# The first two row tiles of a ternary feed-forward moved into the last steps of an attention pipeline

## Chip, cores and metric

The kernel runs on one core of one Trainium2 chip. The metric is device time in microseconds (us), the median of the runs. Engines go by the profile's names: PE (TensorE; PEld its weight loads), DVE (VectorE), ACT (ScalarE), POOL (GpSimd), SP (SyncE, here an issuer of DMAs).

## The reference

Four layers act on `x` of 8 batches x 256 rows x 256 columns; each adds a gated cross-attention over 120 context rows a batch and then a gated feed-forward. Layers 1 and 2 have 16-head attentions. What the change touches is the feed-forward of layer 2, the ternary one, on the layer-normed rows:

```python
h = jnp.einsum('btd,hd->bth', x, absmean(W_fc))      # 256 -> 1024, weights in -1, 0, 1
h = jax.nn.gelu(h, approximate=False)
h = layernorm(h, ln_w, ln_b)
return jnp.einsum('bth,dh->btd', h, absmean(W_proj)) # 1024 -> 256
```

## The kernel before

Every engine has its own instruction stream, written out by hand; an engine runs its stream in order, and semaphores (`wait_ge`, `then_inc`) tie the streams together. No planner sets the order.

**The pipeline.** `stream()` runs the two 16-head attentions as one software pipeline over 16 units (unit v is one batch of one layer, `UN` = 16), in steps s = 0 to 17. In step s the engines work on unit s (`scores`, `maxima`), unit s-1 (`turned_scores`, `exps`, `attend`) and unit s-2 (`turn_O`, `normalize`, `turn_back`, `output`, `add_output`). A side line takes unit s-4 through the feed-forward's layer norm: DVE `side_stats` and `side_norm`, PE `side_turn` (transpose into PSUM bank 6), ACT `take_side` (high half in f16), DVE `side_low` (low half in f16; semaphore `f1 lo`). POOL adds the feed-forward's bias row to `x` (`add_bias`, L588) and computes reciprocal roots (`rstd_side`, L583).

**The ternary feed-forward** works on 16 tiles of 128 rows. Tile t goes through these steps, each on one engine:

- PE `tern_hidden(t)`: two halves of 4 matmuls, 128x512 each, into PSUM banks 0 and 1 (even t) or 2 and 3 (odd t).
- ACT `gelu(t)` (L1656): two 128x512 Gelus from those banks into `h2` (two buffers in SBUF); it waits until `weigh(t-2)` and `tern_stats(t-2)` have read their buffer.
- DVE `tern_stats(t)` (L2226, L2228): mean and variance of the 1024 columns.
- POOL `weigh(t)` (L594): `hw = h2 * wrow`, 128x1024, both inputs in SBUF, two buffers; `spread(t)` (L598, L600): reciprocal root, after `tern_stats(t)`.
- PE `tern_turn(t)` (L1302): 8 transposes of `hw` into banks 4 and 5, which have one buffer: each half waits for `tern_low(t-1)`.
- ACT `take_high(t)` (L1411, f16) and DVE `tern_low(t)` (L2233, f16) split the transposes into two f16 halves.
- PE `tern_out(t)`: 16 matmuls 128x256 into bank 7; it waits for `tern_low(t)` and `tern_add(t-1)`.
- DVE `tern_add(t)`: L1730, L1732 (reads bank 7), L1735 (`x += ty * nrs`, both tensor inputs in SBUF).

Tiles 0 and 1 have their `tern_hidden` in pipeline step 17. Then a loop over t follows. The order within one round of it, on each engine:

- PE: `tern_hidden(t)`, `tern_turn(t-1)`, `tern_out(t-2)`
- ACT: `gelu(t)`, `take_high(t-1)`
- DVE: `tern_add(t-3)`, `tern_stats(t)`, `tern_low(t-1)`
- POOL: `weigh(t)`, `spread(t)`

Work of the side line and of the next layer stands between these: on DVE `side_norm(14)` in round 3, `side_stats(15)` in round 4, `side_low(14)` in round 6, `side_norm(15)` (L2203) in round 7, `side_low(15)` in round 10, `first_stats` (L1742) in round 13, `first_rows` (L1757) in round 14; on POOL `rstd_side(15)` after round 5, `add_bias` after rounds 6 and 8, a reciprocal root after round 13; on PE `side_turn` after rounds 4 and 8, and in the last rounds the next layer's `last_z`, `last_keys`, `last_scores`. After the loop come the last attention (`one_gate(3)`, 668 to 726 us) and eight experts (726 us to the end).

Of the kernel before, what the change touches and what calls it, by code (L numbers as in the profile page):

```python
# [13 lines left out]
P = 128  # L14
# [43 lines left out]
def flamingo_kernel(nc, d, out):  # L58
    ctx = ExitStack()
    with ctx:  # L60
# [57 lines left out]


        c = Cut(arena)  # L120
        z = c.take(4 * D, "p (t n) -> p t n", t=4)
        zT = c.take(2 * KC * SQ, "p (u k n) -> p u k n", u=2, k=KC)
        z2 = c.take(4 * D, "p (t n) -> p t n", t=4)
# [547 lines left out]
        def _(pe):  # L671
            def mm(o, l, r, a, b):
                return pe.matmul(o, l, r, start=a, stop=b)  # L673
# [421 lines left out]
            def stream():  # L1095
# [120 lines left out]
                def turn_O(v):  # L1216
                    pe.wait_ge(q["O_sb"], v + 1)
                    for t in range(TB):
                        for g_ in range(4):
                            m = pe.transpose(OW[:, 512 * t + g_ * P:512 * t + (g_ + 1) * P], OP[:, g_, t * P:(t + 1) * P], ident[:, :])  # L1220
                    m.then_inc(q["t_ps"], 1)
# [57 lines left out]
                def tern_rows():  # L1279
# [3 lines left out]
                        m = mm(psum[7][:, a * D:(a + 1) * D], selrow[0:4, a:a + 1].to_broadcast([4, P]), bQ[0:4, :], True, True)  # L1283
                    m.then_inc(su["trow_ps"], 1)

                def tern_hidden(t):
                    pe.wait_ge(f1["lo"], t // 2 + 1)
                    if t >= 2:
                        pe.wait_ge(f2["h_sb"], 2 * t - 2)
                    for j in range(2):  # L1290
                        for k in range(KC):
                            for a in range(2):
                                m = mm(psum[2 * (t % 2) + j][:, :], zTs[:, a, k, t * P:(t + 1) * P], wf[:, k, j * 512:(j + 1) * 512],
                                       k == 0 and a == 0, k == KC - 1 and a == 1)
                        m.then_inc(f2["h_ps"], 1)

                def tern_turn(t):
                    pe.wait_ge(f2["hw"], t + 1)
# [28 lines left out]
                for s in range(UN + 2):  # L1327
                    now, new, old, past = s < UN, s + 1 < UN, 1 <= s <= UN, 2 <= s
                    free, spectrum, late = s >= 4, 4 <= s < NB + 4, s >= NB + 4 and new
                    if now:  # L1330
                        scores(s, 0)
                    if old:
                        turn_max(s - 1)
                    if free and not late:
                        side_turn(s - 4)
                    elif new:
                        turn_z(s + 1)
                    if s == 1:
                        values(1)
                    if past:  # L1340
                        attend(s - 2, 1)
                    if new and (free or s == 0):
                        keys(s + 1)
                    if s == 0:
                        tern_rows()
                    if s == UN + 1:
                        tern_hidden(0)
                    if old:
                        turned_scores(s - 1, 0)
                    if 1 <= s < 4:  # L1350
                        queries(s + 1)
                    if past:
                        turn_O(s - 2)
                    if spectrum:
                        turn_z(s + 1)
                    if late:
                        queries(s + 1)
                    if spectrum:
                        spectral(s - 4)
                    if s == UN + 1:  # L1360
                        tern_hidden(1)
                    if now:
                        scores(s, 1)
                    if spectrum or s == 0:
                        queries(s + 1)
                    elif new and not free:
                        keys(s + 1)
                    if late:
                        side_turn(s - 4)
                    if old:  # L1370
                        attend(s - 1, 0)
                    if past:
                        turn_back(s - 2)
                    if old:
                        turned_scores(s - 1, 1)
                    if past and not free:
                        output(s - 2)
                    if new and s:
                        values(s + 1)
                    if free:  # L1380
                        output(s - 2)
                tern_turn(0)
                for t in range(2, NT + 2):
                    if t < NT:
                        tern_hidden(t)
                    if t - 1 < NT:
                        tern_turn(t - 1)
                    if t == NT - 1:
                        last_z(0)
                    elif t == NT:  # L1390
                        last_keys(0)
                    elif t == NT + 1:
                        last_keys(1)
                        last_scores(0)
                    tern_out(t - 2)
                    if t == 4:
                        side_turn(UN - 2)
                    elif t == 8:
                        side_turn(UN - 1)
# [9 lines left out]
        def _(act):  # L1409
# [176 lines left out]
            def stream():  # L1586
# [57 lines left out]
                def take_side(j):  # L1644
                    act.wait_ge(f1["zT_ps"], j + 1)
                    k = j - NB
                    copy(zST if j < NB else zTs[:, 0, :, k * SQ:(k + 1) * SQ], psum[6].rearrange("p (k n) -> p k n", k=KC))\
                        .then_inc(f1["zT_sb"], 1)

                def gelu(t):  # L1650
                    if t >= 2:
                        act.wait_ge(f2["hw"], t - 1)
                        act.wait_ge(f2["st2"], t - 1)
                    for j in range(2):
                        act.wait_ge(f2["h_ps"], 2 * t + j + 1)
                        nc.scalar.activation(h2[:, t % 2, j * 512:(j + 1) * 512], psum[2 * (t % 2) + j][:, :], ACT.Gelu)\  # L1656
                            .then_inc(f2["h_sb"], 1)

                def take_high(t):
                    if t >= 2:  # L1660
# [10 lines left out]
                for s in range(UN + 2):  # L1671
                    new, old, past = s + 1 < UN, 1 <= s <= UN, 2 <= s
                    free, spectrum, late = s >= 4, 4 <= s < NB + 4, s >= NB + 4 and new
                    if old:
                        take_max(s - 1)
                    if free and not late:
                        take_side(s - 4)
                    elif new:
                        take_z(s + 1)
                    if past:  # L1680
                        take_O(s - 2)
                    if new and (free or s == 0):
                        take_keys(s + 1)
                    if s == UN + 1:
                        gelu(0)
                        gelu(1)
                    if old:
                        exps(s - 1, 0)
                    if spectrum:
                        take_z(s + 1)  # L1690
                    if new:
                        take_queries(s + 1)
                    if late:
                        take_side(s - 4)
                    if past and not free:
                        take_back(s - 2)
                    if 1 <= s < 4:
                        take_keys(s + 1)
                    if past and free:
                        take_back(s - 2)  # L1700
                    if old:
                        exps(s - 1, 1)
                take_high(0)
# [20 lines left out]
        def _(v):  # L1724
# [392 lines left out]
            def stream():  # L2117
# [99 lines left out]
                def add_spectral(j):  # L2217
                    v.wait_ge(f1["y_ps"], j + 1)
                    xt = x[:, 2 * j:2 * j + 2, :].rearrange("p t n -> p (t n)")
                    V.tensor_tensor(xt, psum[7], xt, ALU.add).then_inc(f1["x"], 1)  # L2220

                def tern_stats(t):
                    n = t % 4
                    for j in range(2):
                        v.wait_ge(f2["h_sb"], 2 * t + j + 1)
                        V.bn_stats(st[:, 2 * (t % 2) + j, :], h2[:, t % 2, j * 512:(j + 1) * 512])  # L2226
                    v.drain()
                    V.bn_aggr(mx[:, n, 0:2], st[:, 2 * (t % 2):2 * (t % 2) + 2, :]).then_inc(f2["st2"], 1)  # L2228
# [18 lines left out]
                for s in range(UN + 2):  # L2247
# [5 lines left out]
                        V.tensor_scalar(bQ, psum[7][:, D:2 * D], tg[:, 6:7], None, ALU.mult).then_inc(su["trow_sb"], 1)  # L2253
                    if s == 1:
                        take_values(1)
                    if s >= UN - 1:
                        side_low(s - 4)
                    if s + 2 < UN:
                        norm_batch(s + 2)
# [3 lines left out]
                        side_stats(s - 3)  # L2263
                    if s >= 2:
                        normalize(s - 2)
                    if 4 <= s < NB + 4:
                        add_spectral(s - 4)
                    if s < UN:
                        maxima(s, 1)
                    if NB + 4 <= s < UN - 1:  # L2270
                        side_low(s - 4)
                    if s + 2 < UN:
# [6 lines left out]
                        tern_stats(0)  # L2279
                    if s >= 2:  # L2280
                        add_output(s - 2)
                tern_low(0)
                tern_stats(1)
                tern_low(1)
# [105 lines left out]
```

## Time and profile before

| what | us |
|---|---|
| median of 3 runs | 860.87 |
| the runs | 856.32, 861.07, 860.87 |
| the profiled execution | 857.71 |
| its span in the trace | 856.0 |
| busy in the span: PE, DVE, ACT, POOL | 826.2, 460.6, 332.8, 218.6 |

The profile is of one execution. Its times of day are microseconds from the span's start; the profiled execution is 1.7 us longer than the span. A row's duration is that of one instruction, or from the first start to the last end of a merged run of equal ones (x8 means eight). Neighbours on an engine overlap by some hundredths up to a tenth of a microsecond, so that the step of a stream is read from start to start.

### The profile page before, as it was taken

How to read it: one execution, taken by the hardware profiler on the slowest of the kernel's cores; microseconds unless marked ns; L12 is line 12 of the kernel's file. 1: busy time of each engine (PE TensorE's matmuls, PEld its weight loads, DVE VectorE, ACT ScalarE, POOL GpSimd, SP SyncE). 2: the span in 40 equal slices, each digit the busy share in tenths (PEclk: the TensorE clock that was granted, in tenths of full speed). 3: DMA queues.
4: the chain of work that ended last, by engine and by line, in shares of the span. 5: the costliest groups of instructions: out<-in, count | busy, mean ns of one | idle time of the engine just before them, and what ended most of it. 6: DMA issues, size and time to landing. Idle time of an engine off the chain costs nothing.

```text
span 856.0 us, 15295 instructions
## 1 busy us (share of the span) xinstructions
PE 826.2 (97%) x5862; PEld 642.9 (75%) x5870; DVE 460.6 (54%) x1245; ACT 332.8 (39%) x642; POOL 218.6 (26%) x248
## 2 busy tenths in 40 slices
PE   8999999999999998999999999988999998999996
PEld 7885675688888886677777777756777777888885
DVE  3774875500132327687778777765998887100000
ACT  3345112213222224564556455646455444321211
POOL 1211333021334310010002201113776224321212
PEclk9999999999999999999999999999999999999998
DMA  7143901035555347000000000000000012454541
GB/s 248 27 148 98 323 2 53 26 108 215 171 197 174 117 127 286 1 2 2 2 2 1 2 2 2 2 1 2 1 1 2 26 38 90 147 197 134 190 137 23
DMA packets 35427, 71.14 MB, mean 83 GB/s; under 512 B 10642, under 2 KB 25370, under 8 KB 30491
## 3 DMA queue, kind: packets, MB, share of 16 engines
q1 hardware_dynamic: 28489, 60.46, 19.9%
q0 software_dynamic: 6144, 8.31, 5.0%
q10 hardware_dynamic: 722, 1.39, 0.4%
q8 instruction: 47, 0.77, 0.4%
q14 instruction: 25, 0.20, 0.1%
HBM read 55.50 MB, written 14.80 MB: 82 GB/s over the span
## 4 chain that ended last, share of the span: by engine, by line
PE 86%; DVE 7%; DVEq 2%; issue 1%; ACT 1%; DMA 1%; ACTq 0%; POOLq 0%; POOL 0%
PE banks L673 78%; DVE small L2163 2%; PE banks L1220 2%; PE banks L1302 1%; PE banks L820 1%; DMA ctxT<-in_ctxT 1%; PE banks L1234 1%; PE banks L1037 1%; ACT arena L1629 1%; PE banks L1258 1%; PE banks L1111 1%; PE banks L769 1%; DVE arena L1757 1%; DVEq L2164 0%; DVE small L1742 0%
## 5 line engine op out<-in xcount | busy, mean ns | idle before, releaser
L673 PE MATMUL banks<-arena 32*120 32x256 f32 (+6 forms) x1848 | 167.8, 375 | 7.5 <-DVE small L2163 4.2
L1411 ACT ACTIVATE arena<-banks 128x512 f32<-128x512 f32 (+4 forms) x183 | 105.5, 597 | 153.0 <-PE banks L1184 32.1
L673 PEld LDWEIGHTS banks<-arena 32*120 32x120 f32 (+5 forms) x1848 | 106.2, 163 | 37.6 <-issue 16.1
L673 PE MATMUL banks<-ffw,arena 128*128 128x256 bf16 (+2 forms) x632 | 116.7, 338 | 0.8 <-DVE x L1735 0.3
L673 PE MATMUL banks<-arena,ew 128*128 128x256 f32 x512 | 113.2, 379 | 0.7 <-ACT arena L1411 0.7
L673 PE MATMUL banks<-ew,arena 128*128 128x256 f32 x512 | 113.3, 379 | 0.0
L673 PEld LDWEIGHTS banks<-arena,ew 128*128 128x128 f32 x512 | 97.2, 190 | 14.3 <-ACT arena L1411 1.1
L673 PEld LDWEIGHTS banks<-ew,arena 128*128 128x128 f32 x512 | 96.2, 190 | 12.5
L673 PEld LDWEIGHTS banks<-ffw,arena 128*128 128x128 f16 (+1 forms) x640 | 84.4, 135 | 24.5 <-issue 3.1
L2163 DVE TENSOR_REDUCE small<-banks 128x16 f32<-128x1920 f32 x32 | 69.0, 2157 | 18.2 <-PE banks L673 18.0
L1629 ACT ACTIVATE arena<-banks,mcol 120x2048 f32<-120x2048 f32 x32 | 63.2, 1974 | 16.2 <-PE banks L673 16.2
L2110 DVE TENSOR_SCALAR arena<-banks,arena 128x256 f32<-128x256 f32 x16 | 7.1, 479 | 110.3 <-PE banks L673 110.3
L578 POOL TENSOR_TENSOR small<-small,mhalf 128x2 f32<-128x2 f32 x16 | 11.1, 693 | 195.4 <-DVE small L2134 195.4
L673 PE MATMUL banks<-arena,ffw 128*128 128x512 f32 x128 | 58.6, 601 | 0.0
L1570 ACT ACTIVATE arena<-banks,b1T 128x256 f32<-128x256 f32 x64 | 26.9, 471 | 77.0 <-PE banks L673 77.0
L1441 ACT ACTIVATE arena<-banks,b1T 128x512 f32<-128x512 f32 x32 | 21.9, 687 | 76.9 <-PE banks L673 76.9
L1572 ACT ACTIVATE arena<-banks 128x256 f32<-128x256 f32 x64 | 21.1, 381 | 78.1 <-PE banks L673 78.1
L456 POOL TENSOR_TENSOR small<-small,mhalf 128x2 f32<-128x2 f32 x31 | 22.7, 731 | 95.7 <-DVE small L1747 95.5
L2079 DVE TENSOR_SCALAR small<-arena,tg 128x2 f32<-128x2 f32 x8 | 1.8, 228 | 82.6 <-PE banks L673 82.6
L543 POOL DMA_INDIRECT arena<-zrow,small x16 | 17.8, 1115 | 101.4 <-DVE arena L2092 55.0
L533 POOL DMA_INDIRECT out<-arena x14 | 21.8, 1559 | 80.4 <-DVE arena L2110 64.8
L673 PEld LDWEIGHTS banks<-arena,ffw 128*128 128x128 f32 x128 | 22.8, 190 | 22.5 <-issue 22.3
(258 smaller groups left out, 1256.5 us busy)
## 6 DMA issues: line engine op xcount, KB each, us to landing
ew<-in_w SPq DMA_DIRECT2D x32, 1024.0 KB, 7.2
xrow<-arena SPq DMA_DIRECT2D x1, 2064.0 KB, 22.2
zrow<-arena SPq DMA_DIRECT2D x8, 256.0 KB, 2.2
ffw<-in_shared SPq DMA_DIRECT2D x2, 1024.0 KB, 6.7
acc<-x SPq DMA_DIRECT2D x4, 512.0 KB, 3.5
ffw<-in_tern SPq DMA_DIRECT2D x2, 1024.0 KB, 7.9
out<-x SPq DMA_DIRECT2D x8, 256.0 KB, 2.0
arena<-xrow SPq DMA_DIRECT2D x7, 258.0 KB, 4.3
```

What stands on the lines that cost most here:

```text
L456: g.tensor_tensor(rstd[:, 2 * a:2 * a + 2], ve[:, 2 * a:2 * a + 2], mhalf[:, 0:2], ALU.pow).then_inc(q["rstd"], 1)
L533: g.indirect_dma_start(to, bass.IndirectOffsetOnAxis(ap=at(e, j), axis=0), eout[:, e % 2, j, :], None, compute_op=ALU.add, **kw).then_inc( ...
L543: g.indirect_dma_start(G[:, u, j, 0:ROW], None, zrow, bass.IndirectOffsetOnAxis(ap=idx[:, TB * e + j:TB * e + j + 1], axis=0))\
L578: g.tensor_tensor(rstd[:, 2 * u:2 * u + 2], ve[:, 2 * u:2 * u + 2], mhalf[:, 0:2], ALU.pow)\
L673: return pe.matmul(o, l, r, start=a, stop=b)
L1220: m = pe.transpose(OW[:, 512 * t + g_ * P:512 * t + (g_ + 1) * P], OP[:, g_, t * P:(t + 1) * P], ident[:, :])
L1411: return nc.scalar.activation(o, i_, ACT.Copy)
L1441: nc.scalar.activation(hT[:, m_, :], psum[m_ % 4][:, :], ACT.Gelu_apprx_tanh, bias=b1T[:, E * MC + m_:E * MC + m_ + 1]).then_inc(sh["h_sb" ...
L1570: m = nc.scalar.activation(heT[:, u, m_, :], src, ACT.Gelu_apprx_tanh, bias=b1T[:, n * MC + m_:n * MC + m_ + 1])
L1572: m = nc.scalar.activation(heT[:, u, m_, :], src, ACT.Relu)
L1629: nc.scalar.activation(PT[0:SK, c].rearrange("p h n -> p (h n)"), SC[0:SK, :], ACT.Exp, bias=mcol[0:SK, L - 1, k:k + 1]).then_inc(q["p_exp ...
L2163: V.tensor_reduce(nmx[:, t, :], s, AX.X, ALU.max, negate=True).then_inc(q["max"], 1)
```

## The change

The hidden rows of tiles 0 and 1 are computed earlier, in steps 15 and 16 of the pipeline, in four halves (`first_hidden(0)` to `(3)`), all into PSUM bank 6. DVE copies each half, as raw f32, into 2048 columns at the start of the arena (`hraw`, where `z` and `zT` lay), by `take_hidden`. `gelu(0)` and `gelu(1)` read from there, not from PSUM. In step 17 PE computes tiles 2 and 3 in place of 0 and 1, and in the loop `tern_hidden(t + 2)` stands at the end of round t, behind `tern_out(t-2)`, in place of `tern_hidden(t)` at its front. Since bank 6 is taken, `side_turn(12)`, `take_side(12)` and `side_low(12)` move to later places in step 16. No DMA is added, removed or moved. In the diff, the hunks are those of PE, then ACT, then DVE.

```diff
+        hraw = arena[:, 0:2 * HID].rearrange("p (u n) -> p u n", u=2)
...
                 def tern_hidden(t):
                     pe.wait_ge(f1["lo"], t // 2 + 1)
-                    if t >= 2:
+                    if t >= 4:
                         pe.wait_ge(f2["h_sb"], 2 * t - 2)
                     for j in range(2):
...
+                        half_hidden(psum[2 * (t % 2) + j][:, :], t, j).then_inc(f2["h_ps"], 1)
+
+                def first_hidden(n):
+                    if n == 0:
+                        pe.wait_ge(f1["lo"], NB - 4)
+                    pe.wait_ge(su["trow_sb"], 2 + n)
+                    half_hidden(psum[6][:, :], n // 2, n % 2).then_inc(su["trow_ps"], 1)
...
                     if free and not late:
-                        side_turn(s - 4)
+                        if s != UN:
+                            side_turn(s - 4)
...
                     if s == UN + 1:
-                        tern_hidden(0)
+                        tern_hidden(2)
...
                     if past:
                         turn_O(s - 2)
+                    if s == UN - 1:
+                        first_hidden(0)
+                    elif s == UN:
+                        first_hidden(3)
...
                     if s == UN + 1:
-                        tern_hidden(1)
+                        tern_hidden(3)
...
                     if past:
                         turn_back(s - 2)
+                    if s == UN - 1:
+                        first_hidden(1)
+                    elif s == UN:
+                        pe.wait_ge(su["trow_sb"], 6)
+                        side_turn(s - 4)
                     if old:
                         turned_scores(s - 1, 1)
...
                     if free:
                         output(s - 2)
+                    if s == UN - 1:
+                        first_hidden(2)
                 tern_turn(0)
                 for t in range(2, NT + 2):
-                    if t < NT:
-                        tern_hidden(t)
                     if t - 1 < NT:
                         tern_turn(t - 1)
...
                     tern_out(t - 2)
+                    if t + 2 < NT:
+                        tern_hidden(t + 2)
...
                     for j in range(2):
-                        act.wait_ge(f2["h_ps"], 2 * t + j + 1)
-                        nc.scalar.activation(h2[:, t % 2, j * 512:(j + 1) * 512], psum[2 * (t % 2) + j][:, :], ACT.Gelu)\
-                            .then_inc(f2["h_sb"], 1)
+                        if t < 2:
+                            act.wait_ge(su["trow_sb"], 3 + 2 * t + j)
+                            src = hraw[:, t, j * 512:(j + 1) * 512]
+                        else:
+                            act.wait_ge(f2["h_ps"], 2 * t + j - 3)
+                            src = psum[2 * (t % 2) + j][:, :]
+                        nc.scalar.activation(h2[:, t % 2, j * 512:(j + 1) * 512], src, ACT.Gelu).then_inc(f2["h_sb"], 1)
...
+                    if s == UN:
+                        take_side(s - 4)
                     if old:
                         exps(s - 1, 1)
...
+                def take_hidden(n):
+                    v.wait_ge(su["trow_ps"], 3 + n)
+                    V.tensor_copy(hraw[:, n // 2, (n % 2) * 512:(n % 2 + 1) * 512], psum[6][:, :]).then_inc(su["trow_sb"], 1)
...
-                    if s >= UN - 1:
+                    if s >= UN - 1 and s != UN:
                         side_low(s - 4)
...
                     if s >= 2:
                         normalize(s - 2)
+                    if s == UN - 1:
+                        take_hidden(0)
+                    elif s == UN:
+                        take_hidden(3)
+                        side_low(s - 4)
...
                     if s < UN:
                         maxima(s, 1)
+                    if s == UN - 1:
+                        take_hidden(1)
...
                     if s >= 2:
                         add_output(s - 2)
+                    if s == UN - 1:
+                        take_hidden(2)
```

## Rows read from the trace of the kernel before

**Rows 1.** The page's chain that ended last, by engine.
```profile
PE 86%; DVE 7%; DVEq 2%; issue 1%; ACT 1%; DMA 1%; ACTq 0%; POOLq 0%; POOL 0%
```

**Rows 2.** Busy time by stretch: stretch, length, PE, PEld, DVE, ACT, POOL (instructions), clock.
```profile
561.00:576.00 15.00, 11.70 (x149) 7.60 (x147) 10.03 (x18) 6.54 (x6) 1.80 (x2) 1.00 0.00 1
576.00:586.20 10.20, 8.79 (x107) 6.14 (x108) 3.56 (x10) 6.31 (x6) 1.79 (x2) 1.00 0.01 2
...
608.00:642.00 34.00, 33.79 (x249) 25.40 (x252) 32.13 (x73) 16.64 (x31) 24.11 (x27) 1.00 0.00 1
```

**Rows 3.** Timeline of PE, steps 15 and 16: start, length, instructions, [idle before].
```profile
568.40 0.38 PE L673 MATMUL banks<-browT,ones 3*128 3x480 bf16 x4 [1.04 <-ACT arena L1629]
...
571.88 0.71 PE L673 MATMUL banks<-arena 32*120 32x256 f32 x8 [0.70 <-DVE small L2163]
...
576.10 0.27 PE L1184 MATMUL banks<-identb,arena 128*128 128x128 bf16 x2 [0.94 <-DVE x L2185]
576.23 0.63 PE L1258 MATMUL banks<-ident,arena 128*128 128x128 f32 x4
...
581.48 1.07 PE L673 MATMUL banks<-arena 120*32 120x256 f32 x16 [1.31 <-DVE arena L2179]
```

**Rows 4.** Timeline of DVE, end of step 16: a 128x512 operation that reads PSUM.
```profile
586.38 0.75 DVE L2185 SCALAR_TENSOR_TENSOR x<-banks,tg,x 128x512 f32<-128x512 f32 x1 [4.41 <-PE banks L673]
```

**Rows 5.** Timeline of PE in the loop: an out, a hidden, and turns.
```profile
607.83 1.91 PE L673 MATMUL banks<-ffw,arena 128*128 128x256 bf16 x16 [0.28 <-DVE x L1735]
...
610.00 1.89 PE L673 MATMUL banks<-ffw,arena 128*128 128x512 bf16 x8
611.73 1.04 PE L1302 MATMUL banks<-ident,arena 128*128 128x128 f32 x8
...
638.42 1.04 PE L1302 MATMUL banks<-ident,arena 128*128 128x128 f32 x8
...
642.76 1.04 PE L1302 MATMUL banks<-ident,arena 128*128 128x128 f32 x8
```

**Rows 6.** Timeline of ACT in the loop: second half of a Gelu, the high copies behind it.
```profile
642.96 0.60 ACT L1656 ACTIVATE arena<-banks 128x512 f32<-128x512 f32 x1 [0.18 <-PE banks L673]
643.46 1.08 ACT L1411 ACTIVATE arena<-banks 128x512 f16<-128x512 f32 x2
```

**Rows 7.** Timeline of POOL in the loop: weighings, a root, the two bias rows.
```profile
604.14 1.99 POOL L594 TENSOR_TENSOR arena<-arena 128x1024 f32<-128x1024 f32 x1
...
606.51 0.56 POOL L600 TENSOR_TENSOR small<-small,mhalf 128x1 f32<-128x1 f32 x1
607.39 2.15 POOL L594 TENSOR_TENSOR arena<-arena 128x1024 f32<-128x1024 f32 x1 [0.32 <-ACT arena L1656]
...
619.95 1.10 POOL L588 TENSOR_TENSOR x<-x,arena 128x512 f32<-128x512 f32 x1
...
628.68 1.09 POOL L588 TENSOR_TENSOR x<-x,arena 128x512 f32<-128x512 f32 x1
```

**Rows 8.** Timeline of DVE in the loop: adds, stats, a side norm.
```profile
605.66 0.95 DVE L2203 TENSOR_SCALAR arena<-x,small,arena 128x256 f32<-128x256 f32 x2
...
607.20 0.48 DVE L1735 SCALAR_TENSOR_TENSOR x<-arena,small,x 128x256 f32<-128x256 f32 x1
...
620.35 0.97 DVE L1735 SCALAR_TENSOR_TENSOR x<-arena,small,x 128x256 f32<-128x256 f32 x1
...
625.18 0.48 DVE L1735 SCALAR_TENSOR_TENSOR x<-arena,small,x 128x256 f32<-128x256 f32 x1
625.59 1.28 DVE L2226 BATCH_NORM_STATS2 small<-arena 128x6 f32<-128x512 f32 x2
626.94 0.21 DVE L2228 BATCH_NORM_AGGREGATE small<-small 128x2 f32<-128x12 f32 x1
...
628.88 1.17 DVE L1735 SCALAR_TENSOR_TENSOR x<-arena,small,x 128x256 f32<-128x256 f32 x1
...
656.21 0.48 DVE L1735 SCALAR_TENSOR_TENSOR x<-arena,small,x 128x256 f32<-128x256 f32 x1
```

More of the change, by code:

```diff
@@ L1284, in tern_rows, with half_hidden @@
                     m.then_inc(su["trow_ps"], 1)
+                def half_hidden(bank, t, j):
+                    for k in range(KC):
+                        for a in range(2):
+                            m = mm(bank, zTs[:, a, k, t * P:(t + 1) * P], wf[:, k, j * 512:(j + 1) * 512],
+                                   k == 0 and a == 0, k == KC - 1 and a == 1)
+                    return m
                 def tern_hidden(t):
                     pe.wait_ge(f1["lo"], t // 2 + 1)
-                    if t >= 2:
+                    if t >= 4:
                         pe.wait_ge(f2["h_sb"], 2 * t - 2)
                     for j in range(2):
[L1291 to L1295, printed above, removed]
+                        half_hidden(psum[2 * (t % 2) + j][:, :], t, j).then_inc(f2["h_ps"], 1)
[4 more added lines that the diff above has]
+                    half_hidden(psum[6][:, :], n // 2, n % 2).then_inc(su["trow_ps"], 1)
                 def tern_turn(t):
@@ L1676, in stream @@
                     if free and not late:
-                        take_side(s - 4)
+                        if s != UN:
+                            take_side(s - 4)
                     elif new:
@@ L1700, in stream @@
                         take_back(s - 2)
+                    if s == UN:
+                        take_side(s - 4)
                     if old:
```

## The prediction, before the result was known

> **What bounds the kernel now.** I read the page's chain of waits first: PE carries most of it [rows 1], so a matmul taken off PE can count. Then busy time by stretch. In the loop of the ternary feed-forward PE works 33.79 of 34 us, but DVE works 32.13: a second engine stands right behind the first [rows 2]. In steps 15 and 16 of the pipeline PE and DVE both have idle time [rows 2]. Third, the timelines, engine by engine. PE's round of the loop lasts 4.34 us, from the turn at 638.42 to the one at 642.76 [rows 5]; DVE's barest round lasts 3.70, from the add at 625.18 to the one at 628.88 [rows 8]. Last, the starts on POOL against those of DVE's adds. The reader should see that today the weighing starts only when the Gelu has been released by PE (607.39, idle 0.32 before it, released by ACT), and that this is just after DVE's add of 607.20 [rows 7, 8].
>
> **The change, part by part.** All sums are against the profiled execution, 857.71 us (span 856.0), 3.2 below the median of 860.87.
>
> Hidden halves in steps 15 and 16. One half costs 0.87, half of 610.00 to 611.73 [rows 5]; four cost 3.48. They stand in front of PE's four waits of 1.04, 0.70, 0.94 and 1.31, 3.99 together [rows 3]. The second is 0.17 too long for its gap; the next gap has 0.07 to spare and the last 0.44. Bounds: 0 if all fit, +3.48 if none does; I take 0, because gap after gap agrees with it. The cover is the waits for ACT's exponentials and DVE's maxima, add and normalize; were those early, each half would cost its 0.87.
>
> The moved side line. `side_turn(12)` (0.63 at most, at 576.23 [rows 3]) leaves the front of step 16, which pulls the step forward, and comes back ahead of the second turned scores, which takes it back: 0. `take_side(12)` is some 0.54 on ACT, half of 1.08 [rows 6], which has 3.9 us idle in that stretch [rows 2]; `side_low(12)` and the four copies go to DVE, idle 5.0 in the one stretch and 6.6 in the other [rows 2]. A 128x512 copy from PSUM has no row; between 0 and the 0.75 of a 128x512 operation that also reads SBUF [rows 4], I take 0.75. The last of these, `side_low(12)`, lies in the 4.41 before 586.38 [rows 4]. POOL's `add_bias(5)` follows `side_norm(13)` and starts later, on an engine idle for 8.4 of 10.2 us [rows 2]. No DMA is issued or passed: 0.
>
> Gelu from the arena. Today's Gelu from PSUM takes 0.60 a half [rows 6]. No row reads SBUF; 0.1 either way on four of them is covered, because the copy behind them waits for PE's `turn_back(15)`. I take 0.
>
> Step 17 has the same matmuls for other tiles: 0.
>
> The loop, PE alone. Rounds 2 to 13 hold the same matmuls as before, with tile t+2 in place of t. Round 2's turn now meets the wait for `tern_low(0)`, which the hidden rows used to cover, so of 1.73 taken away there little comes forward, and at 607.83 PE waits for DVE's add anyway [rows 5]. Rounds 14 and 15 lose 1.73 each, but DVE's 3.70 lets only 4.34 - 3.70 = 0.64 of each through, and `first_rows` takes about half of the 1.28 back: **-0.6**. If nothing else happened, that would be the answer.
>
> What the earlier Gelu sets off. The hidden rows of tile t+1 now lie ready one round earlier, so its Gelu runs as soon as ACT is free, behind the high copies of tile t-1. These end 1.78 after the turn began (643.46 + 1.08 against 642.76 [rows 5, 6]); the Gelu's two halves take some 1.1 more, so the weighing could begin 2.9 after the turn and last 1.99 [rows 7]. DVE's add of tile t-2 waits for an out that ends 2.6 after the start of the same turn (4.34 less the hidden's 1.73), and its L1735 starts about 0.6 later (606.61 to 607.20 [rows 8]), at 3.2: inside the weighing. These two do not run together. L1735 takes 0.48, but 0.97 and 1.17 in the two places where a `tensor_tensor` of POOL was already running, and it ended 0.27 and 0.28 after that one's end (621.32 against 621.05, 630.05 against 629.77 [rows 7, 8]). The other way round, the weighing that began during the add of 607.20 took 2.15 instead of 1.99 [rows 7, 8]. After 0.70 and 0.89 of overlap both lengthened adds still had 0.28 of their 0.48 ahead of them, so a hold up to shortly before POOL's end fits better than a shared rate. A shared rate is the lower bound: 0.20 done in 0.70 would leave some 0.13 of the add at the weighing's end, 0.15 less per tile and 1.5 in all. I take the hold.
>
> The Trainium skill, page "SBUF — State Buffer", section "Who interferes with whom", says that a VectorE instruction with two SBUF inputs and a GpSimd one that reads SBUF exclude each other for a whole instruction, the one that came first going first. The two lengthened adds, 0.97 and 1.17, agree with it; by it the sum is the one with the hold.
>
> From this comes a ring. Let E be the end of one L1735. The stats start 0.07 before E, and the aggregate ends 1.49 after it (625.66 to 627.15 [rows 8]). The root on POOL needs 0.94 (606.13 to 607.07 [rows 7]): 2.43. Behind it in POOL's queue the next weighing, its Gelu long done, runs to 4.42, and the next L1735, which DVE had ready at 3.22, ends 0.28 later: **4.70 per tile**, above PE's 4.34. The ring holds itself, because POOL is 0.8 ahead of DVE each time. PE waits behind it: `tern_out` needs `tern_add`.
>
> The sum. The ring begins at tile 1: `weigh(4)` starts at 607.07, 0.13 before the add's 607.20, which then ends at 607.07 + 1.99 + 0.28 = 609.34 instead of 607.68: **+1.66**. From there to tile 12, the last that a weighing can hold up, are 11 tiles: 11 x 4.70 = 51.7, against 656.69 - 607.68 = 49.0 before [rows 8]: **+2.7**. Work that today lies beside the path enters the ring. On POOL, a root of 0.56 after round 5 and a bias row of 1.10 after round 6 [rows 7]: **+1.7**. In round 7 `side_norm(15)`: the one at 605.66 ended 0.48 after the weighing beside it, and the add behind it 1.07 after that (606.61 to 607.68 [rows 7, 8]), so 4.42 + 0.48 + 1.07 = 5.97 instead of 4.70: **+1.3**. After round 8 the bias row holds the add instead of the weighing, 2.43 + 1.09 + 0.28 = 3.80 (-0.9), and the weighing behind it comes some 0.4 late: **-0.5**. Rounds 13 and 14 with `first_stats`, its root and `first_rows`: an estimate of **+0.9** from the same pieces. Together +7.8 at tile 12; the last rounds, free of hidden rows, give back at most 0.6, and I take 0.2. **Sum: +7.6.** The next attention and the experts follow in one chain and move by that. The profiled execution would be at 865.3; the median plus the same is 868.5. Two of three runs lie at the upper level and one at the lower, so I say **867**.
>
> **The rivals.**
>
> *The port does not bind.* The weighings keep clear of the adds, or the overlap costs less than its hold. For it: the first collision hangs on 0.13 us, and only two adds in sixteen were lengthened. Against it: at PE's own pace the add falls inside the weighing by 0.3. PE then sets the time: -0.6, 857.1 by the profile, 860.3 by the median. Not slower.
>
> *All of the 3.48 is gained*: 854.2 or 857.4. For it: PE is busy throughout the loop. Against it: DVE's 3.70 and its waits at 607.83.
>
> *The halves lengthen steps 15 and 16.* Bank 6 is single: each half waits for DVE's copy of the one before. Place: ahead of the second scores and turned scores. It decides if a copy comes after the half's gap has closed; then up to 3.48 are added, 861.2 or 864.4, without a ring. Against it: DVE is idle a third of step 15.
>
> **How the numbers follow.** The ring 0.77, the port not binding 0.14, all gained 0.04, longer steps 0.05. The ring's own bounds: without the first collision -1.3, since the add's wait comes back in part in the next rounds; at a shared rate -1.5; with the small terms (3.4 together) half as large or half as large again, 1.7 either way. So +3 to +9. The range 859.5 to 871.5 takes in the ring with the spread of the runs, and the longer steps, and leaves out most of the two faster cases. One per cent, 8.6 us, is about what a measurement of this kernel can tell from no change: only the upper part of the ring's range lies beyond 869.5. Slower 0.32, same 0.65, faster 0.03.
>
> **What would show it.** Right: L1735's median rises from 0.48 to well over 1; weighings start straight behind the root, without a wait for ACT; PE waits for `tern_add` in nearly every round, and turns come about 4.7 apart; 560 to 590 us looks as long as before with PE's four waits nearly gone. Wrong: L1735 stays at 0.48 and turns at 4.34; or steps 15 and 16 are longer; or the gain or loss lies past 668 us.

## The result, and the profile after

The changed kernel takes 868.3 us in the median (866.56 to 872.16, 10 runs) against 859.88 for the kernel before in the same comparison (856.32 to 861.19, 10 runs): ratio 1.0116, 95% interval 1.0091 to 1.014. It is slower, clear of the interval; against the prediction's bound of 1% it lies just beyond, with an interval that begins just below it. The profiled execution took 867.04 us, its span is 865.3. Most kernels here have runs at two levels some 4 us apart, at a mean granted clock of about 0.99 and mostly of 0.995 or more, which is why the small terms below are read from stages of the traces.

The stage that holds all of the change runs from the first scores of step 15 to the start of the last out, tile 15's. Before it lasts 666.44 - 561.40 = 105.04 us; after 676.58 - 560.85 = 115.73: **+10.69**. What follows the last out is 0.84 shorter (188.72 against 189.56 by the spans), and step 15 starts 0.55 earlier.

The chain that ended last, from the page of the kernel after, is first read by engine, then the group of PE's matmuls (busy us and mean ns, idle us ahead of it and what ended it):

```profile
PE 79%; DVE 12%; DVEq 3%; issue 2%; ACT 2%; DMA 1%; POOL 1%; POOLq 0%; SPq 0%; ACTq 0%
...
L674 PE MATMUL banks<-ffw,arena 128*128 128x256 f32 (+2 forms) x630 | 117.7, 340 | 8.4 <-DVE x L1765 7.6
```

PE's share of the chain has fallen from 86% [rows 1] to 79%, and DVE's has risen from 7% to 12%. The matmuls wait for the line that was L1735 and is now L1765, DVE's add. In the waits of PE from 594 to 680 us, kernel after (total, times, longest), little else is left:

```profile
PE banks L674 <- DVE x L1765: 7.6, 10, 2.1
PE banks L770 <- DVE arena L1787: 1.7, 1, 1.7
PE banks L1313 <- DVE arena L2267: 1.1, 1, 1.1
```

The timelines of the kernel after, of POOL, DVE and PE together, show how it begins (POOL's root and weighing, DVE's add and stats, PE's next out) and a few later places:

```profile
605.73 0.56 POOL L601 TENSOR_TENSOR small<-small,mhalf 128x1 f32<-128x1 f32 x1
606.27 1.99 POOL L595 TENSOR_TENSOR arena<-arena 128x1024 f32<-128x1024 f32 x1
...
606.42 2.12 DVE L1765 SCALAR_TENSOR_TENSOR x<-arena,small,x 128x256 f32<-128x256 f32 x1
608.46 1.27 DVE L2260 BATCH_NORM_STATS2 small<-arena 128x6 f32<-128x512 f32 x2
...
608.68 2.42 PE L674 MATMUL banks<-ffw,arena 128*128 128x256 bf16 x16 [2.07 <-DVE x L1765]
...
611.00 2.00 POOL L595 TENSOR_TENSOR arena<-arena 128x1024 f32<-128x1024 f32 x1
...
612.23 0.80 DVE L2225 TENSOR_SCALAR arena<-small 128x2 f32<-128x2 f32 x1
...
628.14 1.99 POOL L595 TENSOR_TENSOR arena<-arena 128x1024 f32<-128x1024 f32 x1
628.22 2.39 DVE L2233 TENSOR_SCALAR arena<-x,small,arena 128x256 f32<-128x256 f32 x2
...
644.95 1.04 PE L1313 MATMUL banks<-ident,arena 128*128 128x128 f32 x8
...
648.55 1.99 POOL L595 TENSOR_TENSOR arena<-arena 128x1024 f32<-128x1024 f32 x1
649.30 1.53 DVE L1765 SCALAR_TENSOR_TENSOR x<-arena,small,x 128x256 f32<-128x256 f32 x1
649.70 1.04 PE L1313 MATMUL banks<-ident,arena 128*128 128x128 f32 x8
654.44 1.04 PE L1313 MATMUL banks<-ident,arena 128*128 128x128 f32 x8
...
663.39 2.41 DVE L1787 TENSOR_SCALAR arena<-x,small 128x256 f32<-128x256 f32 x2
...
665.85 0.66 PE L770 MATMUL banks<-ident,arena 128*128 128x128 f32 x4 [1.67 <-DVE arena L1787]
```

The weighing now starts straight behind the root, without the idle time and the wait for ACT that it had before [rows 7]. It leads the add by 0.15 us; the add of 0.48 [rows 8] takes 2.12 and ends 0.28 after POOL's row, and PE stands for 2.07. Where nothing else comes between, at tiles 8 and 9, the same happens: the add of 649.30 ends 0.29 after the weighing, and turns are 4.75 and 4.74 apart, against 4.34 [rows 5]. Other rows of DVE are held in the same way: the two-column row L2225 of `side_stats(15)` takes 0.80, L2233 of `side_norm(15)` takes 2.39 (0.95 in [rows 8], where a weighing ran beside it; 0.73 with none, in a run below), and L1787, `first_rows`, takes 2.41 and keeps PE waiting for 1.67.

Steps 15 and 16 are as long as before: from the first scores of step 15 to the hidden rows of step 17 it is 26.58 us (560.85 to 587.43), before 26.54. Of PE's four waits there [rows 3] two are left, at 0.18 and 0.45:

```profile
567.84 0.38 PE L674 MATMUL banks<-browT,ones 3*128 3x480 bf16 x4 [0.18 <-ACT arena L1652]
567.88 0.68 DVE L2254 COPY arena<-banks 128x512 f32<-128x512 f32 x1
...
580.53 1.07 PE L674 MATMUL banks<-arena 120*32 120x256 f32 x16 [0.45 <-DVE arena L2209]
...
589.67 2.19 ACT L1684 ACTIVATE arena<-arena 128x512 f32<-128x512 f32 x4
```

The last row is the four Gelus from the arena: 2.19 for the four in a row, no longer than the 0.60 each that the prediction put.

### The profile page after: what moved, and what is told of

Read it like the earlier page. It is cut to its first block, busy times and chain, and to the rows that moved or that the text cites. A ratio compares the mean times of both kernels' runs of the same rounds, so it can differ in the third digit from the quotient of the medians.

```text
span 865.3 us, 15297 instructions
## 1 busy us (share of the span) xinstructions
PE 827.0 (96%) x5860; PEld 640.4 (74%) x5870; DVE 474.5 (55%) x1249; ACT 331.4 (38%) x642; POOL 218.4 (25%) x248
## 4 chain that ended last, share of the span: by engine, by line
PE 79%; DVE 12%; DVEq 3%; issue 2%; ACT 2%; DMA 1%; POOL 1%; POOLq 0%; SPq 0%; ACTq 0%
PE banks L674 72%; DVE small L2193 2%; PE banks L1221 2%; DVE x L1765 2%; DVE arena L2267 1%; PE banks L821 1%; DVE arena L1787 1%; PE banks L1235 1%; DVE small L2260 1%; PE banks L1038 1%; DVEq L2261 1%; ACT arena L1652 1%; DVEq L1763 1%; PE banks L1259 1%; ACT arena L1434 1%
## 5 line engine op out<-in xcount | busy, mean ns | idle before, releaser
L674 PE MATMUL banks<-arena 32*120 32x256 f32 (+6 forms) x1848 | 165.7, 373 | 5.9 <-DVE small L2193 3.5
L674 PEld LDWEIGHTS banks<-arena 32*120 32x120 f32 (+5 forms) x1848 | 104.4, 161 | 36.3 <-issue 15.9
L674 PE MATMUL banks<-ffw,arena 128*128 128x256 f32 (+2 forms) x630 | 117.7, 340 | 8.4 <-DVE x L1765 7.6
```

## The experiments

The theory: the loop is slower because hidden rows that lie ready a round earlier let POOL's weighing overtake DVE's add, and the two exclude each other. The rivals: PE's new order is itself dearer; the halves in steps 15 and 16 cost the time; or only the one collision at tile 1 set it off. All stages below run from the first scores of step 15 to the start of tile 15's out, in the profiled execution.

| kernel | stage, us | against before | ratio and interval of the times |
|---|---|---|---|
| before | 105.04 | | |
| after | 115.73 | +10.69 | 1.0116 (1.0091 to 1.014) |
| after, weighing behind the add | 104.42 | -0.62 | 1.000 (0.998 to 1.002) |
| after, add's operand in PSUM | 109.07 | +4.03 | 1.0026 (1.0012 to 1.004) |
| the same, two weighings held back | 105.05 | +0.01 | 1.0002 (0.9979 to 1.0025) |
| before, add's operand in PSUM | 105.05 | +0.01 | 1.0016 (0.9996 to 1.0035) |
| before, with the new loop order | 118.14 | +13.10 | 1.0147 (1.012 to 1.0174) |
| the same, weighing behind the add | 106.38 | +1.34 | 0.9997 (0.9975 to 1.0019) |
| after, tile 4 alone behind the add | 115.08 | +10.04 | 1.0078 (1.0054 to 1.0101) |
| after, with the old loop order | 104.60 | -0.44 | 1.0005 (0.9984 to 1.0027) |
| the same, weighing behind the add | 104.61 | -0.43 | 1.0009 (0.9992 to 1.0026) |

Three of these stages hold something that the others do not: PE's granted clock falls in their last rounds. The out behind `first_rows` (1.91 in the kernel after) takes 2.73 with the add's operand in PSUM, 3.52 with the new loop order on the kernel before, and 3.13 with tile 4 alone behind the add. From the transposes in front of that out to the last out it is 10.73 us in the kernel after and in the first experiment, but 11.99, 11.92 and 11.54 in these three: 1.26, 1.19 and 0.81 of their stages are put down to the clock. The clock's rows for one of them are in the last section.

**The weighing behind the add.** One wait on POOL, nothing else:

```diff
                 def weigh(t):
...
+                    if t >= 3:
+                        g.wait_ge(f2["x"], t - 2)
                     g.tensor_tensor(hw[:, t % 2], h2[:, t % 2], wrow, ALU.mult).then_inc(f2["hw"], 1)
```

> The changed kernel with one more wait on POOL: weigh(t) starts only after tern_add(t-3), so that no weighing can be under way when an add comes up. Port theory (adds and weighings exclude each other): the adds are back at 0.48 us, PE does not wait for them, turns are 4.34 apart, and the time is that of the kernel before or up to 1 us below (ratio to before 0.998 to 1.001). Rival, the order of PE's loop or the lower clock after PE's gaps costs the time by itself: still 6 us or more above before (ratio 1.007 or more).

All of the loss goes, and the stage ends 0.62 under before. The waits of this kernel, of PE and then of POOL, 594 to 680 us:

```profile
PE banks L676 <- DVE x L1767: 0.9, 2, 0.5
...
POOL arena L597 <- DVE x L1767: 10.2, 9, 2.1
```

PE waits for the add 0.9 us in place of 7.6. It is POOL that now waits, 10.2 us in nine rounds, and nobody behind it pays: turns stand at 642.24, 646.59 and 650.93, 4.35 and 4.34 apart. A wait that was added gives 11.3 us of the stage back, which rules out that PE's order or the halves carry the loss.

**The add's operand in PSUM.** The same order, but `ty` goes to the free half of bank 7, so that the add reads PSUM and SBUF; the second kernel does it to the kernel before.

```diff
-                V.scalar_tensor_tensor(ty[:, t % 2], wQ, mx[:, n, 0:1], psum[7][:, 0:D], ALU.mult, ALU.subtract)
+                V.scalar_tensor_tensor(psum[7][:, D:2 * D], wQ, mx[:, n, 0:1], psum[7][:, 0:D], ALU.mult, ALU.subtract)
...
-                V.scalar_tensor_tensor(x[:, t, :], ty[:, t % 2], nrs[:, n:n + 1], x[:, t, :], ALU.mult, ALU.add).then_inc(f2["x"], 1)
+                V.scalar_tensor_tensor(x[:, t, :], psum[7][:, D:2 * D], nrs[:, n:n + 1], x[:, t, :], ALU.mult, ALU.add).then_inc(f2["x"], 1)
```

> The changed kernel with the intermediate row of tern_add written to the free half of PSUM bank 7 and read from there, so that the add (L1765) has one input in SBUF and one in PSUM; no order and no wait is changed. Port theory: the add stays near 0.5 us even while a weighing runs beside it; side_norm(15) and first_rows, which still read SBUF alone, may each lose up to 2 us; the time is 0 to 2 us above before (ratio 0.999 to 1.003). Rival, it is the order (DVE, POOL and PE wait for each other by semaphores, not for a port): the add may be short, but PE still waits for it and the time stays 6 us or more above before.

> Control: the kernel before with the intermediate row of tern_add in PSUM as in the run above. Port theory: the two lengthened adds (0.97 and 1.17) become 0.5 and nothing else moves, since PE carries the loop: within 1 us of before (ratio 0.999 to 1.001). If the step through PSUM itself gains or costs more, the run above has to be read against this one.

The control's stage is unchanged, so the place of the operand costs nothing by itself; its ratio of 1.0016 has an interval that holds 1. In the changed kernel every add is back at 0.48 or 0.49, though weighings still run beside adds, and 6.7 of the 10.7 us go. Of the 4.03 left, 1.26 is the clock's; the rest lies in DVE's other rows, of which the timelines of that kernel show the two longest:

```profile
623.82 2.41 DVE L2233 TENSOR_SCALAR arena<-x,small,arena 128x256 f32<-128x256 f32 x2
624.08 2.00 POOL L595 TENSOR_TENSOR arena<-arena 128x1024 f32<-128x1024 f32 x1 [0.31 <-ACT arena L1684]
626.83 0.48 DVE L1765 SCALAR_TENSOR_TENSOR x<-banks,small,x 128x256 f32<-128x256 f32 x1
...
656.21 2.46 DVE L1787 TENSOR_SCALAR arena<-x,small 128x256 f32<-128x256 f32 x2
...
658.72 0.66 PE L770 MATMUL banks<-ident,arena 128*128 128x128 f32 x4 [1.72 <-DVE arena L1787]
```

The same was then run with the wait before two weighings only, those beside these two rows:

```diff
                 def weigh(t):
...
+                    if t in (8, 15):
+                        g.wait_ge(f2["x"], t - 2)
```

> The changed kernel with the add's operand in PSUM, and in addition the wait on the add for two weighings alone, those of tiles 8 and 15, which held side_norm(15) (2.41 us) and first_rows (2.46) although the adds were free. Theory: what was left of the loss with the operand in PSUM (0.0026, 3.5 us at the lower of its two time levels) is the hold of DVE's other operations with two SBUF inputs; with the two weighings behind them PE's waits of 0.83, 1.72 and 0.51 go: ratio 0.999 to 1.001, side_norm(15) at 0.95, first_rows at 0.74. Rival: the operand in PSUM itself costs DVE or PE time (the control on the kernel before came out at 1.0016): ratio stays at 1.002 or above with both rows short.

The held rows in that kernel, with the two-column row of `side_stats(15)` first:

```profile
615.51 0.80 DVE L2227 TENSOR_SCALAR arena<-small 128x2 f32<-128x2 f32 x1
...
627.92 0.73 DVE L2235 TENSOR_SCALAR arena<-x,small,arena 128x256 f32<-128x256 f32 x2
...
659.31 0.73 DVE L1789 TENSOR_SCALAR arena<-x,small 128x256 f32<-128x256 f32 x2
```

`side_norm(15)` and `first_rows` are short, and 4.02 us of the stage go, 1.26 of them with a clock that now stays at 1.00 there: the hold of the add and of these two rows, with the fall of the clock behind the second, accounts for the whole loss against before. The 0.63 by which this stage still lies above the first experiment's matches the one row that is still held: `side_stats(15)`'s two columns take 0.80, against 0.17 in the first experiment (610.87), and PE waits 0.61 for the add behind them. The rival, that the operand in PSUM costs, falls. PE's wait of 0.51 did not go, though it was expected to; it is there in the first of these experiments too. (The expectation speaks of two SBUF inputs; these rows are `tensor_scalar` operations with one tensor input and scalar columns.)

**The lead without the halves.** The kernel before, with the new order in the loop alone; then the same with the wait on POOL for t >= 3.

```diff
                 tern_turn(0)
+                tern_hidden(2)
+                tern_hidden(3)
                 for t in range(2, NT + 2):
-                    if t < NT:
-                        tern_hidden(t)
...
                     tern_out(t - 2)
+                    if t + 2 < NT:
+                        tern_hidden(t + 2)
```

> The kernel before with the loop order of the changed one and nothing else: hidden rows of tiles 0 and 1 stay in step 17 and go through PSUM, tiles 2 and 3 follow the first turn, and tile t+2 stands behind out(t-2). No halves in steps 15 and 16, no copies, Gelu from PSUM. Port theory: the ring comes with the early Gelu alone; adds of 1 to 2 us, turns 4.7 and more apart, 7 to 11 us above before (ratio 1.008 to 1.013). Rival, the halves in the pipeline or the copies through the arena are the cost: within 2 us of before.

> The kernel before with the loop order of the change (hidden rows one tile earlier; tiles 2 and 3 behind the first turn) and the wait in front of POOL's weighing: weigh(t) from tile 3 on starts only after DVE's add of tile t-3. The early halves stay out. Theory: the lead alone cost 12.9 us only through weighings that run ahead of the adds, so all of it goes: adds at 0.48, turns 4.35 apart, ratio 0.997 to 1.003. Against the changed kernel with the same wait it then also prices the early halves: equal (within 0.002) if they only swap idle time of PE in steps 15 and 16 for idle time at the end, 0.004 above it if the halves had brought 3.48 there. Rival: PE's order itself (hidden rows behind the out) costs time, ratio 1.006 or more with adds at 0.48.

The lead alone costs more than the whole change, and more than was expected; 1.19 of its 13.10 is the clock's. PE's waits for the add, 594 to 680 us, without and with the wait on POOL:

```profile
PE banks L673 <- DVE x L1737: 8.2, 11, 1.9
```

```profile
PE banks L675 <- DVE x L1739: 0.8, 2, 0.5
```

So the ring needs nothing of the early halves. The wait takes 11.76 us off the stage, not all of the 13.10: 1.34 stays, of which PE's waits in the last rounds, 0.51 for the add and 0.17 for POOL, are a part; the rest was not traced. By the stages the halves bring 2.4 us beside the lead (118.14 to 115.73), or 1.2 without that 1.19, and 2.0 with the wait on POOL (106.38 to 104.42). The ratios of the two kernels with the wait, 0.9997 and 1.000, agree within 0.002, as one of the two expected outcomes had it, but their intervals are too wide to tell 2 us from nothing; the stages speak for a part of the 3.48.

**One weighing alone.** The changed kernel with the wait before `weigh(4)` only, the first that collided.

```diff
                 def weigh(t):
...
+                    if t == 4:
+                        g.wait_ge(f2["x"], t - 2)
```

> The changed kernel with the wait in front of one weighing alone, that of tile 4, the first that collided (it began 0.15 us ahead of the add of tile 1). Theory: a weighing that runs ahead of the add comes of the order, not of that one 0.15: with the wait everywhere POOL stood waiting for the add nine times. So the ring begins a tile or two later and the time is that of the change less at most 3 us: ratio 1.008 to 1.012, PE waiting for the add some 8 times. Rival: the first collision alone starts the ring and without it PE sets the pace: ratio 0.998 to 1.003, adds at 0.48.

The ring comes back at once. Timelines of DVE and POOL, this kernel:

```profile
606.45 0.48 DVE L1767 SCALAR_TENSOR_TENSOR x<-arena,small,x 128x256 f32<-128x256 f32 x1
607.11 2.00 POOL L597 TENSOR_TENSOR arena<-arena 128x1024 f32<-128x1024 f32 x1 [0.78 <-DVE x L1767]
...
609.97 2.00 POOL L597 TENSOR_TENSOR arena<-arena 128x1024 f32<-128x1024 f32 x1
610.62 1.36 DVE L2227 TENSOR_SCALAR arena<-small 128x2 f32<-128x2 f32 x1
...
616.18 1.99 POOL L597 TENSOR_TENSOR arena<-arena 128x1024 f32<-128x1024 f32 x1
616.26 2.19 DVE L1767 SCALAR_TENSOR_TENSOR x<-arena,small,x 128x256 f32<-128x256 f32 x1
```

The add of tile 1 is free, but the next weighing catches a two-column row of the side line (1.36 us, against 0.17 for the same row at 610.87 in the first experiment) and the one after that an add. The stage is 0.65 shorter than after, or 1.46 without the clock's 0.81 in its last rounds. The ratio, 1.0078, lies just under the 1.008 to 1.012 that was expected, and far over the rival's.

**The halves without the lead.** The changed kernel with hidden rows at the front of the round again and none in step 17; then the same with the wait on POOL.

```diff
-                    if s == UN + 1:
-                        tern_hidden(2)
...
-                    if s == UN + 1:
-                        tern_hidden(3)
...
                 for t in range(2, NT + 2):
+                    if t < NT:
+                        tern_hidden(t)
...
-                    if t + 2 < NT:
-                        tern_hidden(t + 2)
```

> The changed kernel with the loop order of the kernel before: the four early halves stay in steps 15 and 16, step 17 has no hidden rows, and hidden rows of tile t stand at the front of round t again, so that the Gelus and weighings are as late as before. Theory: without the lead POOL's weighing falls behind DVE's add again and no ring forms; the 3.48 us taken from step 17 are then on PE's path, and as PE is the bound from there on, up to 3.4 come through: ratio 0.996 to 0.998, first scores of step 15 to the last out 101.6 to 103 against 105.04. Rival 1: DVE's chain of step 17 and round 2 holds the start, as in the change: 0.999 to 1.001, with PE idle ahead of the first turns. Rival 2: the port binds here too: adds over 1 us, ratio above 1.005.

> The kernel with early halves and the loop order of before, plus the wait of weigh(t) on the add of tile t-3. Theory: at that order the weighing starts just behind the add anyway, the wait holds it up by at most 0.3 us a tile and POOL has slack for that: the same as without the wait, within 0.002, and faster than before by 0.002 to 0.004. Rival: the weighing becomes the last thing that the turn waits for: 0.3 us on some ten tiles, 3 us more than without the wait, PE waiting for POOL at the turns.

The first theory, that PE would gain up to 3.4 here, fell; its first rival came nearest. Timeline of PE in step 17, without the wait on POOL:

```profile
588.61 1.09 PE L1221 MATMUL banks<-ident,arena 128*128 128x128 f32 x8 [1.14 <-ACT arena L1430]
590.92 0.66 PE L1235 MATMUL banks<-ident,arena 128*128 128x128 f32 x4 [1.22 <-DVE arena L2205]
592.59 1.99 PE L674 MATMUL banks<-Wo,arena 128*128 128x256 f32 x8 [1.02 <-ACT arena L1430]
```

Without hidden rows in step 17 PE waits there for ACT and DVE, 1.14 + 1.22 + 1.02 = 3.38, of which 0.74 was there before (at 593.39). The hidden rows had covered a chain of other work. Of the 3.48 taken out of step 17 some 2.6 turn into these waits, and the stage gains 0.44. The wait on POOL costs nothing in that order (104.61), as expected; the gain of 0.002 to 0.004 over before, expected with it, did not come. No version tried is faster than before by more than the measurement can tell; the first experiment has the shortest stage.

## Why the prediction was right and wrong

The mechanism was the predicted one, and the range held the time; on which side of 1% it would fall did not come out as forecast: 1.16% lies just beyond (its interval begins at 0.91%), to which 0.32 was given, and 0.65 to no change. The step that failed is the sum: the stage grew by 10.69 in place of 7.6. That the predicted 867 lies so close to 868.3 is in part luck: the 0.84 behind the last out and the 0.55 ahead of step 15 took back nearly half of the miss.

- **Halves at 0 in steps 15 and 16**: right, 26.58 against 26.54. The copy put at 0.75 takes 0.68, the Gelus are as put.
- **PE alone, -0.6**: the size was right, -0.62 with the weighing held back. The traces show in part where the rest of the 3.48 went: 1.07 where the first turn waits for `tern_low`, as said, and 0.43 (0.28 before) and 0.51 in waits for the add.
- **Lead of 0.13, hold up to 0.28 after POOL's end**: measured 0.15 and 0.28 (606.27 + 1.99 to 606.42 + 2.12). The growth up to the first collision's end, put at 1.66, is 1.4.
- **Hold, not shared rate**: right. The Trainium skill, page "SBUF — State Buffer", section "Who interferes with whom", lets one of the two have the shared ports for a whole instruction, and says that a VectorE operation with at most one SBUF input, outside its two-port modes, does not contend. The runs agree: with the operand in PSUM the add stays at 0.48 beside weighings, and with it in the arena it took 2.12. The same section names `tensor_scalar` among the operations that can enter the two-port modes and then contend; L2233 and L1787 are such rows, at 2.39 and 2.41. Not every `tensor_scalar` was held: L1760, of one column, keeps its 0.20 inside weighings (644.48 and 648.63, weighings from 643.80 and 648.55), while the two-column L2225 took 0.80.
- **The ring holds itself**: right by the run with one weighing held back. The bound that went with it, -1.3 without the first collision, is about met where the holds end: from the first scores of step 15 to the end of `first_rows` it is 103.48 in that run against 104.95, -1.47, although the next row of DVE was caught instead of the add; some 0.4 of it is the clock's (next paragraph). Over the whole stage only -0.65 is left, as the clock fell in that run's last rounds.
- **4.70 per tile**: 4.75 and 4.74, by the turns and by the ends of the adds from tile 7 to 9.

Where the sum was short, by ends of adds in the trace after, each step less 4.70: tile 1 to 2 takes 5.54 (+0.84, put at 0), because `side_stats(15)` enters the ring and its row of two columns is held (0.80 for 0.17). Tile 2 to 3 takes 5.80 (+1.10, put at 0.56); the run without the first collision, whose clock stays at 1.00 there, takes 5.41, so some 0.4 is put down to the clock (last section). Tile 3 to 4 gives +1.10 for the bias row and tile 4 to 5 +1.30 for `side_norm(15)`, both as put. Tiles 5 to 7 give +0.26 where -0.5 was put: the gain of 0.87 behind the second bias row is there, but then the late weighing held the next add for 2.23. Tiles 9 to 12 give +1.93 where 0.9 was put: +1.32 in the step to tile 12, where `first_rows` was held by a whole weighing (2.41 for the 0.73 of the run with two weighings held back), which the estimate from "the same pieces" had not counted; +0.39 to tile 10, where DVE sits idle for 0.42 at 652.45 with no releaser in the profile, so that its cause is open; +0.22 to tile 11. Together with 0.09 from tiles 7 to 9 that is 6.6 instead of 3.4. With 1.4 for the first collision and 2.7 for the bare rounds it makes up the 10.7; the last rounds gave back 0.04 in place of 0.2.

So the rule was applied to too few instructions. The prediction looked for the add in every round and for `side_norm(15)`; `side_stats(15)` and `first_rows` stand on the same engine and were held in the same way, and of the 3.2 by which the small terms were short their rounds carry 0.84 and, with the idle time of 0.42 in it, 1.03. The late weighing behind the second bias row carries 0.76, and tile 2 to 3 carries 0.54. One sign to look for was wrong too: the add's median did not rise well over 1 us but to 0.555, as eight of sixteen adds were lengthened; where another row was caught, the add behind it was free. PE waited for the add in 10 rounds, not in nearly all.

## What to carry to other kernels

Moving a producer earlier is not free where its consumer sits on an engine that shares a resource with the bound's second engine: here an earlier Gelu made POOL overtake DVE, and one wait, which put POOL back behind the add, gave 11.3 us of the stage back though POOL stood idle in it for 10.2. When such a hold is found, look at all instructions of the held engine, not only at the one on the path. Before work is taken out of a stretch to fill gaps elsewhere, look at what it covers where it stands now.

## What the runs showed of the hardware beyond that

PE's granted clock fell behind the first collision, which was not foreseen. Windows of the kernel after (stretch, length, busy us and instructions of PE, PEld, DVE, ACT, POOL, clock, DMA):

```profile
606.00:609.00 3.00, 0.93 (x9) 0.70 (x8) 2.92 (x3) 2.06 (x4) 2.25 (x2) 1.00 0.00 0
609.00:612.00 3.00, 2.78 (x17) 1.91 (x16) 2.85 (x8) 0.00 (x0) 1.75 (x3) 0.65 0.00 0
612.00:615.00 3.00, 3.00 (x17) 1.84 (x16) 2.85 (x8) 0.03 (x1) 1.00 (x1) 0.78 0.00 0
```

PE had worked 0.93 us of three; then part of the next two stretches ran at the lower of its two levels (1.2 GHz in place of 2.4), and the out of 1.91 took 2.42. Most of that was covered, as DVE and POOL set the pace there. Where it fell in the last rounds, behind PE's wait for `first_rows`, nothing of the ring was left to cover it. The kernel before with the new loop order:

```profile
666.00:669.00 3.00, 1.40 (x8) 1.00 (x9) 2.92 (x6) 0.67 (x2) 0.89 (x1) 0.86 0.00 0
669.00:672.00 3.00, 3.00 (x18) 2.21 (x16) 1.97 (x6) 0.00 (x0) 1.96 (x5) 0.57 0.03 5
```

The out of 668.25 took 3.52 there. The kernel after waited for `first_rows` as long (1.67 in both), and its clock stayed at 1.00.

The same difference stands between executions in the last attention. The first row is the first experiment's, the others are of the control with the operand in PSUM:

```profile
702.00:706.00 4.00, 2.43 (x24) 2.08 (x22) 3.51 (x16) 1.31 (x6) 0.78 (x1) 1.00 0.00 0
...
702.00:706.00 4.00, 2.43 (x12) 1.76 (x11) 2.98 (x13) 1.40 (x6) 0.78 (x1) 0.81 0.00 0
706.00:710.00 4.00, 3.69 (x22) 3.14 (x20) 2.96 (x12) 0.89 (x3) 0.69 (x1) 0.50 0.17 66
710.00:714.00 4.00, 4.00 (x19) 3.93 (x19) 2.25 (x11) 0.00 (x0) 1.86 (x2) 0.50 0.10 35
```

PE was busy for 2.43 of 4.00 us in both; the clock kept 1.00 in the one and fell to 0.50 in the other. Of the eleven profiled executions, the five with a mean clock of 0.993 or less have such a fall, at 60 to 76 us or at 702 to 716 us, and the other six have none there. What decides was not tried.
